# Attention units on TensorE: the second weighting of the unit before moves ahead of the score and both turnings

### What is the reference?

```python
attn = jnp.einsum('bhnd,bhmd->bhnm', qn, kn)
attn = attn * scale[None]
...
attn = attn + bias[None]
attn = jax.nn.softmax(attn, axis=-1)
out = jnp.einsum('bhnm,bhmd->bhnd', attn, v).transpose(0, 2, 1, 3).reshape(b, N, c)
```

### Which lines change?

In each slot with a unit, TensorE's program takes the second weighting of the unit before first, then the score of the next unit, then both turnings of this unit one right after the other, and then this unit's first weighting. The waits of each step are the same as before: the second turning waits for ScalarE's copy of the first, the weighting for the copy of its half, the score for VectorE's reading of the last score.

```diff
@@ -1359,11 +1359,11 @@
                     pe.wait_ge(*turned_ready.now(m))
                     score(0, m)
                 elif unit is not None:
+                    if unit % GROUP:
+                        weigh(unit - 1, 1, m)
                     if unit % GROUP < GROUP - 1:
                         score(unit + 1, m)
                     turn(unit, 0, m)
-                    if unit % GROUP:
-                        weigh(unit - 1, 1, m)
                     turn(unit, 1, m)
                     weigh(unit, 0, m)
                 elif group is not None:
```

### Where does the old version spend its time?

How to read it: one execution, slowest core, us unless ns; L and a number is a source line. 1 busy time by engine, 2 the same in 40 slices (tenths; PEclk the granted TensorE clock), 3 DMA queues, 4 the chain that set the end, 5 groups by cost and what they waited for, 6 DMA issues and landing times. The chain is left out here.

```text
span 18031.6 us, 185741 instructions
## 1 busy us (share of the span) xinstructions
PE 13412.8 (74%) x59620; PEld 8361.3 (46%) x59620; DVE 11850.0 (66%) x14833; ACT 4730.1 (26%) x7425; POOL 10371.2 (58%) x10837
## 2 busy tenths in 40 slices
PE   5777677766777677767776876677767675799987
PEld 3455444544454454435443544354535442455542
DVE  2235775577557756774677467746765777799975
ACT  2332222222222222222222222222322222222235
POOL 0027776777677767776777677777777774100012
PEclk9877776777677767776777677667767776899988
DMA  1012232233223322332233223222322231000000
GB/s 38 18 27 64 80 96 59 68 84 93 58 69 88 90 56 70 90 89 54 72 91 87 51 74 93 78 58 77 94 71 61 76 98 56 6 1 1 1 6 16
DMA packets 792143, 1108.12 MB, mean 61 GB/s; under 512 B 479968, under 2 KB 587713, under 8 KB 790285
## 3 DMA queue, kind: packets, MB, share of 16 engines
q0 software_dynamic: 440320, 864.71, 17.9%
q1 hardware_dynamic: 350824, 231.19, 5.5%
HBM read 1048.17 MB, written 49.00 MB: 61 GB/s over the span
## 5 line engine op out<-in xcount | busy, mean ns | idle before, releaser
L1153 POOL DMA_INDIRECT def_patches<-def2a_table,def_index x3136 | 2989.7, 953 | 1104.3 <-issue 922.1
L1153 POOL DMA_INDIRECT def_patches<-def2b_table,def_index x3136 | 2972.2, 948 | 1002.9 <-issue 938.6
L1799 DVE TENSOR_TENSOR def_patches<-def_patches,def_sums_ps 128x1344 f32<-128x1344 f32 (+3 forms) x1408 | 1975.2, 1403 | 2365.7 <-DMA def_patches<-def1b_table,def_index 758.4
L1295 PE MATMUL pre_ps<-pre_work,attn_value 128*32 128x128 f32 x18432 | 3276.9, 337 | 0.0
L1801 DVE TENSOR_REDUCE def_sums_ps<-def_patches 128x336 f32<-128x1344 f32 (+3 forms) x1408 | 3095.4, 2198 | 48.6
L1295 PEld LDWEIGHTS pre_ps<-pre_work,attn_value 128*32 128x32 f32 x18432 | 2283.3, 135 | 784.3 <-issue 566.9
L1540 ACT ACTIVATE pre_work<-pre_ps 128x512 f32<-128x512 f32 x2304 | 1375.6, 597 | 4340.6 <-PE pre_ps L1285 4316.3
L1285 PE MATMUL pre_ps<-ident,pre_work 128*128 128x128 f32 x9216 | 2040.1, 360 | 556.1 <-ACT pre_work L1533 527.5
L1459 PE MATMUL def_wide_ps<-def_off_w,def_image 128*128 128x98 f32 (+4 forms) x12640 | 2284.2, 316 | 3.6 <-ACT def_image L1593 3.6
L1272 PE MATMUL pre_ps<-attn_turned 64*128 64x512 bf16 x2304 | 868.0, 464 | 1827.8 <-DVE attn_low L1706 1591.9
L1706 DVE CUSTOM_DVE_ANT_0 pre_logits<-pre_ps,attn_bias 128x1024 f32<-128x1024 f32 x1152 | 1410.8, 1225 | 1189.3 <-PE pre_ps L1272 757.6
(11 more groups left out here) (337 smaller groups left out, 13583.0 us busy)
## 6 DMA issues: line engine op xcount, KB each, us to landing
attn_bias<-bias_windows SPq DMA_DIRECT2D x576, 240.0 KB
def_patches<-def2a_table,def_index POOLq DMA_INDIRECT x3136
def_patches<-def2b_table,def_index POOLq DMA_INDIRECT x3136
def_patches<-def1a_table,def_index POOLq DMA_INDIRECT x1600
def_patches<-def1b_table,def_index POOLq DMA_INDIRECT x1600
def_patches<-def0a_table,def_index POOLq DMA_INDIRECT x576
def_patches<-def0b_table,def_index POOLq DMA_INDIRECT x576
def_stage<-mid_normed SPq DMA_DIRECT2D x34, 256.0 KB, 4.4
```

The lines of the kernel that those rows point to most:

```text
L1153: nc.gpsimd.indirect_dma_start(patches[:, n % BUFFERS, (t - first) * s.patch:(t - first + 1) * s.patch], None, v.table[:], bass.IndirectOf ...
L1295: last = nc.tensor.matmul(back[lane:lane + LANE, t * P:t * P + P], value[:, at, h, :], probs_t[:, i % 2, at * P:at * P + P], start=(at == ...
L1799: step.then(v_.tensor_tensor(corners, corners, over(shares, one), ALU.mult))
```

### What were the times without the change?

| what | before |
|---|---|
| median of 3 runs (lowest to highest) | 18046.84 us (17999.69 to 18055.55) |
| the profiled execution, its span | 18033.35 us, 18031.6 us |
| TensorE matmul busy | 13412.8 us (74%) |
| VectorE busy | 11850.0 us (66%) |
| GpSimd busy | 10371.2 us (58%) |
| ScalarE busy | 4730.1 us (26%) |

### Faster or slower?

New time over old: 1.0165, so slower.

The changed kernel took 18328.36 us (median of 4 runs, 18318.61 to 18360.83) against 18044.54 us for the kernel before (four runs now), a ratio of 1.0165 with a 95% interval of 1.0144 to 1.0186: slower by 284 us. The profiled execution has a span of 18316.8 us, against 18031.6 us.

A forecast was written before the change was run, and what follows sets the result against it. It took TensorE's own sequence to bound the opening's units and GpSimd's gathers the rest. 57 us for 124 units, taken as 50 for overlap, with almost nothing after, gave 18047 + 50 = 18097 us, range 18030 to 18165.

The forecast's parts named there:

- the loop: After about 1190 us: GpSimd's gathers bound it, filling 13264 of 13920 us; the change would add 0 to 20 us.
- the opening: Two images of attention alone: TensorE's own sequence becomes the bound, 4.51 us a unit against 4.05; 50 us lost.
- 656 us of waits: In the stage after about 1190 us: time left beside GpSimd's issuing and gaps, read as waits for VectorE at stage changes.
- later by up to half a microsecond: After about 1190 us: a slot's TensorE work ends this much later where TensorE is late, a little earlier where VectorE is.
- The way in which it could have ended faster: After about 1190 us: earlier offsets take a sixth off 656 us of waits, 110 us against 50 lost: 17990 us.
- a score held back behind the weighting: Rival set up after the result: VectorE gets the score late because a weighting stands ahead of it; no chance given.
- The amount of work alone: Rival set up after the result: the clock follows how much work there is, not the standing still; no chance given.

### Why was the prediction wrong?

The direction held, the size did not: 50 us more were predicted and 284 came.

The main cause is the bare gap between a unit's two turnings, where the weighting had stood: TensorE stands still there for 0.69 us in each unit while ScalarE copies the first turned half, and in one stretch of the loop TensorE sets the pace of the gathers. (A unit is one head of one tile of 128 queries.) That stretch is the visit to the first convolution's second image, in which TensorE also makes the offsets of the next convolution. Its eight occurrences went from 867 to 1032 us in all. Of these 165 us only 40 are time in which TensorE was not busy; the other 125 are the same products run at a lower granted clock, 0.57 on average for 0.67. Of the 64 tiles of offsets there, 20 ran all or nearly all at half clock (over 7.8 us) before and 53 after. With the changed order in the 64 units beside these visits alone, and the order before in all others, the kernel was 149 us slower than before. What stands in the gap decides: with two of the moved weighting's four products put back between the turnings, and no other work changed, the visits took 882 us at 0.66 and the kernel 1.0036 times the time before, where the change took 1.0165; with three extra products there they took 910 us, with the score there 929, and with the same three products after the second turning 1023.

Point by point:

- In the opening (two images of attention alone) the prediction said that the weighting had hidden the copy and that the bare copy makes TensorE's own sequence the bound of a unit. That was right; its size was too large. A unit was put at 4.51 us and measured 4.33 (4.05 before), since the two weightings in one piece take 1.86 us and not twice 0.99, and the next turning starts 0.54 us after the score and not 0.60. The second turning started 1.34 us after the first, as taken (1.35, though the terms given for it, 0.69 and 0.60, add up to 1.29). The opening lost 42 us where 50 were taken, and part of that nearness is luck: 0.28 us for 124 units make 35, and the other 7 lie outside these steady units and stood in no term.
- The step that failed is the loop. It said that the gathers bind it, that 656 us of waits stand at changes of stage, and that the change would add 0 to 20 us. The loop lost 249. GpSimd's work stayed at 10092 us, but the waits are where another engine sets the pace. They were read as waits for VectorE, but the largest are for indices (250 us before, 443 after), and most of these, in the visits named, hang on TensorE's offsets one step further back. A sum over the loop, in which TensorE is 73% busy (10108 of 13920 us), hid a stretch in which it is 93% busy (102.94 of 110.5 us) and has nothing to give.
- The prediction also took TensorE's products at the lengths they had before, and a slot (one unit's turn in the pipeline) later by up to half a microsecond. In the slot that lost most, 24.8 us for 18.8, a tile of offsets went from 4.70 to 8.15 us, because the clock no longer rose ahead of it. It priced the gap and left out that the clock reacts to it.
- The way in which it could have ended faster, offsets that come sooner because the weighting fills time that is idle anyway, did not come about: the offsets came later. TensorE did wait less for the biased scores in the loop, 971 us for 1562, but 704 us of waits for the copy came in.

The Trainium skill, on the page "TensorE: Matmul & The Clock Gate", section "A second HAM failure mode: psum-queue depth-cycling", tells of another kernel, with bf16 products, in which short idle times between groups of matmuls, from cycling through PSUM banks, made the clock swing between its levels and cost throughput. The eight visits agree in part: a wait of 0.69 us for a PSUM bank in every unit, and a clock of 0.57 for 0.67. The opening does not: the same wait in every unit, and a clock of 0.86 for 0.85 (240 to 1190 us).

The rivals: a score held back behind the weighting is not it, since with the score put first again and the turnings still together the eight visits took 1032 us as well. The amount of work alone is not it either: three extra products in the gap brought the kernel to 1.0059 times the time before, and the same three after the second turning left it at 1.0166.

What stays open is what else sets the clock. With the score in place of the weighting between the turnings TensorE stood still no longer than before the change (54 against 58 us in the eight visits), and yet the clock there was 0.61 and the visits took 929 us: 58 of the 125 us of slower products came back, 66 did not. By this run the standing still as such accounts for about half of the clock's part; whether the rest hangs on which products stand in the gap or on how they follow each other, no run settles. Nor does any show why the same gap left the clock of the opening alone. The smaller losses in the visits ahead of these eight (28 us) and in those to the third convolution (37 and 18 us) were not taken apart.

### What carries over to other kernels?

Work that stands between two halves that share one buffer can be what hides the copy of the first half, as the weighting did here; before it is moved, ask what hides the copy then. Look for the short stretch in which the engine that you slow is the bound, also where it has slack over the whole loop: the waits of the bound engine, by what released them, lead there. Where TensorE runs near its limit, price a new gap not only by its length but by the granted clock of the rows around it: here the same gap went with 0.57 for 0.67 where offsets were made beside it, and with no loss of clock in the opening.

### What did the runs show that was not expected?

What the bare gap cost through the clock was three times the standing still itself (125 against 40 us in the eight visits). Extra products that compute nothing made the changed kernel 192 us faster when they stood in the gap, and raised the loop's clock to 0.76, above the 0.73 of the kernel before. And steady work alone did not raise the clock at once. In the changed kernel, the last two tiles of offsets in one visit to the first convolution's second image:

```profile
3214.55 8.15 PE L1459 MATMUL def_wide_ps<-def_off_w,def_image 128*128 128x50 f32 x30
3222.63 0.66 PE L1461 MATMUL def_wide_ps<-def_off_b,def_pixel 4*128 4x50 f32 x2
3223.22 8.15 PE L1459 MATMUL def_wide_ps<-def_off_w,def_image 128*128 128x50 f32 x30
```

These two tiles follow one another without a gap, 16.8 us of products, and both ran at the 1.2 GHz level throughout (granted clock 0.50). Nor did steady work hold the clock: in the kernel before, a tile that started at 3063.57 us ran at a clock of 1.00, and the next one, with no gap ahead of it, at 0.52.
